# One of the two copies behind five transposes or products moves from ScalarE to VectorE, with new ranks for the order of work

### What is the reference?

```python
x = _layernorm(hidden, ln1_g, ln1_b)
Q, K, V = (low-rank products of x, + bias)          # U (256 x 48) then V (48 x 16) for each head
attn = softmax(where(causal, Q @ K.T / sqrt(16), -1e9))
h = hidden + (attn @ V) @ out_U @ out_V + out_b
x2 = _layernorm(h, ln2_g, ln2_b)
h = h + gelu(x2 @ fc1_U @ fc1_V + fc1_b) @ fc2_U @ fc2_V + fc2_b
x = _layernorm(hidden + h)                          # no gain or bias
y = (fp8(x / s_in) @ fp8(kernel / s_k)) * (s_in * s_k)
out = _layernorm(x + bf16(y) + ffn_bias)
```

### Which lines change?

Five kinds of step get one of their copies on VectorE: the second x1 copy of the first half, and, in the last chunk (rows 896 to 1023), the second copy of the context, of x2 and of the quantised rows, and the scaling of its only feed-forward product. Each moved copy signals a semaphore of its own, and its readers on TensorE wait for both. The scheduler is given their VectorE durations (605, 330 and 200 ns). All rank constants, which set the order of the whole program, have new values too.

```diff
-MAX_LEAD = (87.086, 15.429, 196.403, -128.8)
-RANK_FIRST = -2568.4
-RANK_SCORES = (-202.218, -154.506, -167.971, -134.556)
-RANK_VALUES = (-114.512, 86.09, -26.831, 7.558)
-RANK_CHAIN, RANK_NORM = 892.151, 335.104
-RANK_FETCH = (-159.36, -629.256)
-MLP_LATE = (-739.828, 2722.244, -129.113, 762.527)
-MLP_LAG = (-1698.279, 32.786, 1591.484, 708.936)
-MLP_STEP = 161.923
-RANK_QK = ((4994.721, -4395.171), (3989.052, -139.269))
-RANK_V = (1520.204, 2922.008)
-RANK_FOLD = (-1772.713, 5077.151)
-RANK_X1, RANK_FOLD_O, RANK_FFN_W = 6924.524, -3454.163, 5899.461
-PATIENCE = {"pe": 47.852, "act": 115.169, "dve": 225.191}
+MAX_LEAD = (47.881, -0.315, 181.526, -105.029)
+RANK_FIRST = -3340.604
+RANK_SCORES = (-198.647, -253.192, -234.841, -130.575)
+RANK_VALUES = (-93.233, 88.174, -88.504, 38.375)
+RANK_CHAIN, RANK_NORM = 194.889, 222.007
+RANK_FETCH = (-463.477, -282.073)
+MLP_LATE = (-534.461, 2670.817, -453.022, 525.86)
+MLP_LAG = (-1306.562, 266.651, 1624.818, 709.193)
+MLP_STEP = 147.763
+RANK_QK = ((5419.118, -5997.776), (3522.584, 143.32))
+RANK_V = (958.525, 2272.395)
+RANK_FOLD = (-1757.101, 6283.017)
+RANK_X1, RANK_FOLD_O, RANK_FFN_W = 6732.883, -4399.785, 6878.322
+PATIENCE = {"pe": 27.124, "act": 42.7, "dve": 108.746}
...
+MOVED = (("x1_t.out", (0, 1)), ("ctx_t.out", (NC - 1, 1)), ("x2_t.out", (NC - 1, 1)), ("zq_t.out", (NC - 1, 1)), ("ffn.out", (NC - 1, 0)))
...
     def step(stage, a, engine, ns, rank, after=(), banks=None):
+        if (stage, a) in MOVED:
+            engine, ns = "dve", {"x1_t.out": 605, "ffn.out": 330}.get(stage, 200)
...
+        def need_copies(eng, s, stage, a):
+
+            for ch in range(C):
+                e = (stage, (a, ch))
+                if e in MOVED:
+                    eng.wait_ge(moved_ok[e], 1)
+                else:
+                    eng.wait_ge(s, nth[e])
...
             def x1_t(hf, ch):
+                if ("x1_t.out", (hf, ch)) in MOVED:
+                    return
...
             def qk(hf, f, w):
                 dst = free_bank("qk", hf, f, w)
                 need(pe, fold_sb, FOLDS.index((w, f)) + 1)
-                need(pe, x1t_sb, th("x1_t.out", hf, C - 1))
+                need_copies(pe, x1t_sb, "x1_t.out", hf)
...
+            def x1_t(hf, ch):
+                e = ("x1_t.out", (hf, ch))
+                if e not in MOVED:
+                    return
+                need(dve, x1t_pe, th("x1_t", hf, ch))
+                need(dve, loaded["cols"], 16)
+                dve.tensor_scalar(x1t[:, ch, hf * HALF:(hf + 1) * HALF], psum("x1_t", hf, ch)[:, :], g1[:, ch:ch + 1], b1[:, ch:ch + 1],
+                                  ALU.mult, ALU.add).then_inc(moved_ok[e], 1)
...
+            def ffn_scaled(c, pr):
...
+                dve.tensor_scalar(yb[:, here, :].rearrange(flat), psum("ffn", c, pr)[:, 0:D * len(pairs(c)[pr])], sc[:, 2:3], None,
+                                  ALU.mult).then_inc(moved_ok[e], 1)
```

More of the change, by code:

```diff
@@ L425, in build @@
     for entry in ORDER:
+        if entry in MOVED:
+            nth[entry] = 1
+            continue
         count[entry[0]] = count.get(entry[0], 0) + 1
@@ L614, in build @@
                    "fc2_v.out": y_ok, "zq_t.out": zt_sb, "ffn.out": ffn_y}
+        moved_ok = {e: sem(f"moved_ok{n}") for n, e in enumerate(MOVED)}
+        def need_copies(eng, s, stage, a):
[5 more added lines that the diff above has]
+                    eng.wait_ge(s, nth[e])
         def need(eng, s, n):
@@ L850, in ctx_tr @@
             def ctx_tr(c, ch):
+                if ("ctx_t.out", (c, ch)) in MOVED:
+                    return
                 w = CHUNKS[c][1]
@@ L856, in x2_t @@
             def x2_t(c, ch):
+                if ("x2_t.out", (c, ch)) in MOVED:
+                    return
                 w = CHUNKS[c][1]
@@ L885, in zq_t @@
             def zq_t(c, ch):
+                if ("zq_t.out", (c, ch)) in MOVED:
+                    return
                 w = CHUNKS[c][1]
@@ L891, in ffn @@
             def ffn(c, pr):
+                if ("ffn.out", (c, pr)) in MOVED:
+                    return
                 need(act, ffn_pe, th("ffn", c, pr))
@@ L922, in free_bank @@
                 reader = BANKS[(stage, a)][1]
-                if reader:
+                if reader in MOVED:
+                    pe.wait_ge(moved_ok[reader], 1)
+                elif reader:
                     pe.wait_ge(read_by[reader[0]], nth[reader])
@@ L971, in v @@
                 need(pe, fold_sb, len(FOLDS))
-                need(pe, x1t_sb, (2 * pr // TH + 1) * C)
+                need_copies(pe, x1t_sb, "x1_t.out", 2 * pr // TH)
                 for k in range(2):
@@ L1052, in out_proj @@
                 need(pe, wo_sb, 1)
-                need(pe, ct_sb, th("ctx_t", c, C - 1))
+                need_copies(pe, ct_sb, "ctx_t.out", c)
                 pair_product(dst, c, pr, lambda ch: of_chunk(ctx_t_mem, c, C)[:, ch, :], lambda ch: wo[:, ch, :], C, op_pe)
@@ L1063, in fc1_u @@
                 pe.wait_ge(loaded["fc"], 16)
-                need(pe, x2t_sb, th("x2_t", c, C - 1))
+                need_copies(pe, x2t_sb, "x2_t.out", c)
                 for ch in range(C):
@@ L1095, in ffn @@
                 pe.wait_ge(wf_ok, 7)
-                need(pe, zt_sb, th("zq_t", c, C - 1))
+                need_copies(pe, zt_sb, "zq_t.out", c)
                 pair_product(dst, c, pr, lambda ch: of_chunk(zqt_mem, c, C)[:, ch, :], lambda ch: wf[:, ch, :], C, ffn_pe)
@@ new lines, in ctx_tr, with x2_t @@
+            def ctx_tr(c, ch):
+                w, e = CHUNKS[c][1], ("ctx_t.out", (c, ch))
+                if e not in MOVED:
+                    return
+                need(dve, ct_pe, th("ctx_t", c, ch))
+                need(dve, op_pe, before("out_proj", c))
+                dve.tensor_copy(of_chunk(ctx_t_mem, c, C)[:, ch, :], psum("ctx_t", c, ch)[:, 0:w]).then_inc(moved_ok[e], 1)
+            def x2_t(c, ch):
+                w, e = CHUNKS[c][1], ("x2_t.out", (c, ch))
+                if e not in MOVED:
+                    return
+                need(dve, x2t_pe, th("x2_t", c, ch))
+                need(dve, u_pe, 0 if earlier(c) is None else th("fc1_u", earlier(c)))
+                dve.tensor_scalar(of_chunk(x2t_mem, c, C)[:, ch, :], psum("x2_t", c, ch)[:, 0:w], g2[:, ch:ch + 1], bb2[:, ch:ch + 1],
+                                  ALU.mult, ALU.add).then_inc(moved_ok[e], 1)
@@ new lines, in zq_t @@
+            def zq_t(c, ch):
+                w, e = CHUNKS[c][1], ("zq_t.out", (c, ch))
+                if e not in MOVED:
+                    return
+                need(dve, zt_pe, th("zq_t", c, ch))
+                need(dve, ffn_pe, before("ffn", c))
+                dve.tensor_copy(of_chunk(zqt_mem, c, C)[:, ch, :], psum("zq_t", c, ch)[:, 0:BANK // 2].bitcast(BF16)[:, 0:w]).then_inc(moved_ok[e], 1)
+            def ffn_scaled(c, pr):
+                e = ("ffn.out", (c, pr))
+                if e not in MOVED:
+                    return
+                need(dve, ffn_pe, th("ffn", c, pr))
+                need(dve, scale_ok, 2)
+                need(dve, ffn_sum, before("ffn", c))
+                here, _ = rows_of(c, pr)
+                dve.tensor_scalar(yb[:, here, :].rearrange(flat), psum("ffn", c, pr)[:, 0:D * len(pairs(c)[pr])], sc[:, 2:3], None,
+                                  ALU.mult).then_inc(moved_ok[e], 1)
@@ L1282, in ffn @@
                 here, there = rows_of(c, pr)
-                need(dve, ffn_y, k)
+                if ("ffn.out", (c, pr)) in MOVED:
+                    need(dve, moved_ok["ffn.out", (c, pr)], 1)
+                else:
+                    need(dve, ffn_y, k)
                 need(dve, x2_ok, pairs(c)[pr][-1] + 1)
@@ L1290, in _ @@
             run(dve, {
-                "fold.out": fold, "ffn_w": ffn_w_step,
+                "fold.out": fold, "ffn_w": ffn_w_step, "x1_t.out": x1_t, "ctx_t.out": ctx_tr, "x2_t.out": x2_t, "zq_t.out": zq_t, "ffn.out": ffn_scaled,
                 "ln1_stats": stats(1, "x", lambda t: (x_loaded[t // TH], 16)),
```

### What does the profiler show before the change?

One profiled execution on the slowest core, in us unless ns is written; L12 is line 12 of the kernel. 1 busy time (PEld: TensorE's weight loads), 2 busy tenths in 40 slices (PEclk: granted clock), 3 DMA queues, 4 the chain that ended last, 5 costly groups with the idle time before them and its releaser, 6 DMA issues.

```text
span 252.2 us, 6739 instructions; the slowest of 8 cores (246.8 to 252.2 us)
## 1 busy us (share of the span) xinstructions
PE 236.2 (94%) x2386; PEld 152.5 (60%) x2386; DVE 176.9 (70%) x574; ACT 137.2 (54%) x299; POOL 86.4 (34%) x153
## 2 busy tenths in 40 slices
PE   7599999999999999998999999999999999989980
PEld 7574488664444444474543456458778577879970
DVE  6333789799698988979699708885695821373695
ACT  0204412126575767644767246868788778775620
POOL 8571530043298501105111200793310110265451
PEclk9959999999999999999999999999999999999996
DMA  5996488404364391000000000000002000000002
GB/s 76 235 231 203 150 237 239 132 1 129 125 192 130 60 281 61 1 5 0 3 0 0 6 1 2 3 0 3 3 5 87 0 4 3 3 1 3 3 1 83
DMA packets 8145, 17.02 MB, mean 68 GB/s; under 512 B 1584, under 2 KB 5136, under 8 KB 7888
## 3 DMA queue, kind: packets, MB, share of 16 engines
q1 hardware_dynamic: 7968, 16.59, 23.6%
q10 hardware_dynamic: 144, 0.01, 0.1%
HBM read 12.30 MB, written 4.19 MB: 65 GB/s over the span
## 4 chain that ended last, share of the span: by engine, by line
PE 75%; DVE 6%; issue 6%; DMA 4%; POOL 4%; ACT 3%; POOLq 0%; SPq 0%; DVEq 0%; ACTq 0%
PE bank L1029 13%; PE bank L1011 12%; PE bank L990 11%; PE bank L965 6%; PE bank L1073 5%; PE bank L929 5%; PE bank L1079 5%; PE bank L1047 5%; PE bank L913 4%; DMA early_u<-q_fold 4%; PE bank L976 3%; PE bank L1014 2%; ACT probs L842 2%; PE bank L937 2%; POOL early_x L760 1%
## 5 line engine op out<-in xcount | busy, mean ns | idle before, releaser
L842 ACT ACTIVATE probs<-bank 128x512 f32<-128x512 f32 (+3 forms) x172 | 83.0, 527 | 35.1 <-PE bank L1014 23.9
L1214 DVE CUSTOM_DVE_ANT_0 trash<-bank,mask 128x128 bf16<-128x128 f32 (+3 forms) x128 | 58.6, 484 | 11.1 <-PE bank L990 10.7
L1011 PE MATMUL bank<-slots 112*128 112x128 bf16 (+3 forms) x400 | 55.2, 244 | 1.4 <-ACT probs L842 0.8
L990 PE MATMUL bank<-slots 112*128 112x512 bf16 (+1 forms) x192 | 50.8, 329 | 1.6 <-DVE mx_hi L1214 1.1
L1211 DVE TENSOR_REDUCE mx<-bank 128x1 f32<-128x512 f32 x64 | 44.0, 687 | 6.9 <-PE bank L990 6.3
L1011 PEld LDWEIGHTS bank<-slots 112*128 112x128 bf16 x400 | 30.9, 98 | 23.0 <-ACT probs L842 15.1
L1029 PE MATMUL bank<-probs,vs 128*17 128x128 f32 (+3 forms) x800 | 39.8, 322 | 0.5 <-ACT probs L842 0.5
L990 PEld LDWEIGHTS bank<-slots 112*128 112x128 bf16 x192 | 17.5, 97 | 26.4 <-DVE mx L1211 7.4
L783 POOL TENSOR_SCALAR m_part<-mx 128x4 bf16<-128x4 f32 (+2 forms) x16 | 3.9, 244 | 77.7 <-DVE mx L1222 50.9
L913 PE MATMUL bank<-warm_zero 128*128 128x128 bf16 x398 | 28.6, 232 | 1.6 <-DVE bank L1106 1.6
L913 PEld LDWEIGHTS bank<-warm_zero 128*128 128x128 bf16 x398 | 26.2, 105 | 3.9 <-issue 1.6
(11 more groups left out here) (116 smaller groups left out, 327.5 us busy)
## 6 DMA issues: line engine op xcount, KB each, us to landing
scratch<-early_p SPq DMA_DIRECT2D x8, 384.0 KB, 2.8
slots<-scratch SPq DMA_DIRECT2D x16, 192.0 KB, 3.5
slots<-scratch SPq DMA_DIRECT2D x16, 128.0 KB, 3.3
fc_w<-fc SPq DMA_DIRECT2D x1, 1280.0 KB, 8.7
x<-hidden SPq DMA_DIRECT2D x2, 512.0 KB, 12.2
slots<-scratch SPq DMA_DIRECT2D x16, 64.0 KB, 3.5
early_u<-q_fold SPq DMA_DIRECT2D x2, 432.0 KB, 12.6
early_u<-k_fold SPq DMA_DIRECT2D x2, 432.0 KB, 13.2
```

The costliest lines, as they stand in the source:

```text
L842: act.activation(p[:, u * at_once:(u + 1) * at_once, lo:w], ps[:, :, lo:w], ACT.Exp, scale=SCALE).then_inc(exp_done, 1)
L990: pe.matmul(dst[:, 0:k1 - k0], queries(slice(0, KM), g * HG + hh, i * P, P), keys(slice(0, KM), g * HG + hh, k0, k1 - k0), start=True, sto ...
L1011: last = pe.matmul(dst[:, k * w + lo:(k + 1) * w], keys(slice(0, KM), h, j * P, P), queries(slice(0, KM), h, q0 + lo, w - lo), start=True, ...
L1214: dve.tensor_tensor_reduce(trash[:, k % TRASH, 0:w], a[:, 0:w], mask[:, HALF - w:HALF], 1.0, 3.0 * NEG, ALU.add, ALU.max, dst).then_inc(ro ...
```

### How long did it take before?

| | before |
|---|---|
| time, median of 3 runs | 253.88 us (253.92, 253.88, 250.25) |
| profiled execution: time, span of its slowest core (7) | 253.99 us, 252.2 us |
| spans of the 8 cores | 246.8 to 252.2 us |
| PE busy | 236.2 us (94%) |
| DVE busy | 176.9 us (70%) |
| ACT busy | 137.2 us (54%) |
| POOL busy | 86.4 us (34%) |
| chain that ended last | PE 75%, DVE 6%, issue 6%, DMA 4%, POOL 4%, ACT 3% |
| DVE reduction of 128x512 from PSUM (L1211), x64 | 0.687 us mean |
| filler products (L913), x398 | 28.6 us |

### What was expected?

The prediction took TensorE's queue as the bound from about 48 to 224 us; 0.6 us at the start and 1.0 in the tail, together 1.6, took 253.88 to 252.3 us, placed at 251.5 us, range 247.8 to 254.6.

### Did it help?

Change in run time: +1.1%.

The changed kernel takes 254.29 us (median of 20 executions; the kernel before, timed beside it in as many, 252.35 us). The ratio is taken from the executions in which no half of the chip ran at a lower clock throughout: it is 1.0111, with a 95% interval of 1.0086 to 1.0136. So the kernel is slower by about 2.8 us (the medians differ by 1.9 us), inside the 2% that the verdict calls the same.

A forecast was written before the change was run, and what follows sets the result against it.

The forecast's parts named there:

- TensorE's queue bounds the middle: From about 48 to 224 us TensorE's queue was taken as the bound, busy 58.44 of 60 us between 100 and 160 us.
- The first q/k product comes 0.8 us sooner, of which 0.6 us count: At the start, the second x1 copy on VectorE brings this product about 0.8 us sooner; 0.6 us was counted.
- nearly free: At the start VectorE was taken to have little work, its 128x512 reductions from PSUM averaging 0.687 us.
- The three pairs and the scaling: In the tail, halving three copy pairs to 0.22 + 0.40 + 0.22 us, plus 0.1 to 0.2 for scaling, gains about 1.0 us.
- the condition: The tail's gain of about 1.0 us needs VectorE free of other work at those moments; part may be lost.
- The new ranks reorder everything, which the rows can't price: Across the whole program, the new ranks change the order of all steps; no size was given.
- The way to the slower side that was named: The new order doubles TensorE's idle time in the middle, 4.6 us over 176 us, giving 256.9 us; slower by over 2%: 0.07.

### Why was the prediction wrong?

It placed the time at 251.5 us, a little faster; measured was 1.0111 of before. The range (247.8 to 254.6 us) held the 254.29 us, the direction was wrong. That the range held it is in part luck: the prediction started from the 253.88 us of three executions, and twenty gave 252.35 us.

**Main cause.** The new rank constants put the steps into another order, and this order loses about 1.65 us in each of two places. In the first it makes TensorE wait 1.53 us, near 200 us, for GpSimd to split the last block's row maxima. Behind that wait the granted clock falls from 2.4 to 1.2 GHz for a few microseconds on five of eight cores (on one of them a mean of 0.59 between 200 and 204 us): up to ScalarE's last table load the cores that fell took 208.15 us and one that held 206.5, where no other wait was in the way. The slowest core sets the time. With 20 filler products in the wait and nothing else changed, the clock held there on every core profiled and the kernel took 1.0039 of before (0.9998 to 1.0081) instead of 1.0111. With the new order and all five copies on ScalarE it took 1.0124 (1.0037 to 1.0212), so the order brings the loss without any copy moved; by the lengths of the stages the copies on VectorE take a little of it back there. With the old order and the copies on VectorE the kernel took 1.0054 (1.0015 to 1.0093), so they are no gain by themselves either.

**Second cause.** The tail, from ScalarE's last table load to the end, is 29.35 us and was 27.7. The new order puts the last chunk's x2 transposes behind the third chunk's MLP products, a longer run of fillers and the second chunk's late quantised rows. With the 20 fillers, the second chunk's last rounding step on VectorE, these transposes brought forward and the fillers ahead of them cut, the tail is 28.9 us and the kernel at 1.0015 of before (0.9979 to 1.0052). So this place on TensorE holds some 0.5 us of the 1.65.

Point by point:

- *TensorE's queue bounds the middle.* Right. The wait alone cost little all the same: on core 6, whose clock held, the stretch from the first q/k product to the last table load is 204.20 us, and it was 203.74. On cores 1 and 7, where the clock fell behind the wait, it is 205.85 us.
- *The first q/k product comes 0.8 us sooner, of which 0.6 us count.* The 0.84 us are there: 3.14 us from the first x1 transpose became 2.30. But in the old order, from which the gain was worked out, moving the copies alone made the product later (3.45 us): VectorE, called nearly free, had a weight copy ahead in its line that waited 1.60 us for TensorE. Nearly half of the 0.84 us belongs to the new order, which issues both x1 copies ahead of the weight copies (2.76 us with both still on ScalarE), so the size came out right by luck. The 0.46 us that the copy gives in the new order do reach the table load: on the cores whose clock held and that had no other wait of their own, the stretch from the first x1 transpose is 206.97 us with all copies on ScalarE (two cores) and 206.51 with them on VectorE (one core, and with the second chunk's rounding moved too, 206.51 to 206.54 on three). The fall of the clock buries them.
- *The three pairs and the scaling give 1.0 us in the tail.* This term was mis-sized. In the new order the copies gain 0.2 us (29.55 to 29.35); in the old order they lose 0.75 (27.7 to 28.45), where VectorE's copy of the quantised rows stands behind steps of its own (it began at 241.27 us, ScalarE's half at 240.57). Halving a pair counts only where a next step waits for it. The context's pair ends behind MLP products that TensorE has to do first: on core 6 the output projection starts 4.3 us after the start of the last table load in both kernels (at 223.40 and 223.22 us). The prediction named the condition, that VectorE isn't in other work at those moments, and counted the gain all the same.
- *The new ranks reorder everything, which the rows can't price.* This is the step that failed: what could not be priced was entered as zero, although it touched every step, and the copies five of them. With no copy moved, the new order alone took 1.0124 of before. The way to the slower side that was named, twice the idle time all through the middle and 256.9 us, had the right engine and the wrong form: from 100 to 160 us PE is as busy as before (58.59 us and 58.44). One wait of 1.53 us was enough, since the fall of the clock behind it cost another 1.65 us; and the tail's 1.65 us were in no term.

The Trainium skill, "TensorE: Matmul & The Clock Gate", section "What's actually happening", says that the array's clock is gated by recent activity, at half or full rate, and that the monitor runs freely, not from the kernel's start. The traces fit this: with the same 1.53 us of idle time, five cores fell (mean clock of the execution 0.975 to 0.983) and three did not (0.990 or 0.991), so whether a core falls varies from core to core while this idle time does not.

The Trainium skill, "SBUF — State Buffer", section "Who interferes with whom", says that VectorE and GpSimd share a pair of ports that one of them holds for a whole instruction. This case agrees in one place: a layer norm of 128x256 took 1.35 us while GpSimd rounded 128x512 (226.19 to 227.46 us), and 0.41 us when it did not. But with the rounding moved to VectorE and the collision gone the kernel stayed at 1.010 of before (1.006 to 1.0139), as TensorE took the second chunk's rows first in any case.

Open: how much of the tail's remaining 1.2 us (28.9 against 27.7) comes from VectorE's own queue. The traces point there: in the new order, with or without the copies, VectorE waits 0.68 us for GpSimd's `rstd` of the third chunk, where the kernel before has two sums to do and no wait, and one of these sums, of 128x512, done later, takes 1.10 us instead of 0.69. With the tail's order mended the clock also falls, on four of eight cores, up to 1.4 us before TensorE's last product, where in the kernel before it falls behind it; their tails are 28.8 to 29.0 us on three and 29.8 on one, those of the other four 28.8 to 29.2. No run took this apart.

### What carries over to other kernels?

A change of the order of work is a change of its own, and has to be priced apart from the edit that comes with it: crossing the two (old order with the new code, new order with the old code) showed in two runs which of them costs. Where an engine is the bound, look for the single places in which the new order makes it wait, not only at its share of busy time. On TensorE look at the granted clock behind such a wait: here the stretch with it was 0.5 us longer than before where the clock held and 2.1 us longer where it fell, and fillers in the idle time kept the clock. A step moved to a less busy engine still stands in that engine's line: look at what is ahead of it there.

### What did the runs show of the hardware that was not expected?

A wait of 1.53 us on an otherwise full TensorE was enough for a fall to the lower clock on some cores: in 18 executions of the changed kernel 90 of 144 core records have a mean clock of 0.985 or less, in 24 of the kernel before 2 of 192, and with the 20 fillers 3 of 80. The mean clock also holds falls elsewhere: in each of these kernels the clock falls once more at the end, where TensorE's work is over or nearly so. With the tail's order mended as well it does so earlier (on core 6 about 6.7 us before the end of the span, 4.7 us in the changed kernel), and 26 of 80 records lie at 0.985 or less, though no profiled core fell near 200 us. Among the cores of one execution that had no other wait of their own, the stretch from the first x1 transpose to the last table load is 1.65 us longer where the clock fell (208.15 and 206.5 us).
